# Last stage of a layer in one kernel: x1 of five chunks in SBUF, three accumulating stores, additions after most statistics, first and last chunk in halves

## The chip, the cores and the metric

One core of a Trainium2 chip. Times are device microseconds (us). The kernel before takes 1127.12 us, the median of three runs (1126.63, 1127.12 and 1130.03). An execution with the profiler on took 1121.96 us; every row below is from that one.

## The reference, cut to what matters

A layer of 4 x 1024 tokens of width 256: a state-space mixer, then a mixture of 8 experts (2 for each token) and a shared expert, each with a layer norm ahead of it, a layer norm behind it and the input added. Only the last line matters here:

```python
x = x + _layernorm(_L0_attn_ref(_layernorm(x), ...))
x = x + _layernorm(_L0_ffn_ref(_layernorm(x), ...))
```

So `out = x1 + (y - mean(y)) / sqrt(var(y) + 1e-5)`, token by token, where `x1` is what the mixer's half gave and `y` the sum of the experts' outputs.

## The kernel before, in words

The mixer runs first and leaves three arrays in HBM: `x1_dram` with x1, `xs_dram` with the normalised rows sorted by expert, and `acc_dram` with the shared expert's output. Then `experts` works through 40 slots of up to 256 rows. For each slot SyncE (SP) loads rows (`next_rows`) and weights (`load_chunk`, eight chunks; a load is skipped where the expert has not changed), TensorE (PE) multiplies, VectorE (DVE) and ScalarE (ACT) do the gate, and GpSimd (POOL) adds the slot's output rows to `acc_dram` with indirect DMAs that add in HBM (`add_y`). Slot 36 is the last of the slots that read weights from `single_ring`, whose memory lies over buffers of the mixer, `h`, `s` and `g` among them.

The **last stage** begins when every addition to `acc_dram` has landed. The 4096 tokens are cut into 8 chunks (`NC`) of 4 tiles (`TC`) of 128 tokens; a chunk is 128 partitions x 1024 numbers, 512 KB. Every chunk passes through five hands:

- SP loads it from `acc_dram` to `acc[c]` (L1382), all eight loads issued one after the other.
- DVE takes the statistics, `moments_of(c)`: four bn_stats (L1663), four bn_aggr (L1668), two small tensor_scalar (L1671, L1672).
- POOL turns the variances into `rs` (L1409, a power) and `nm` (L1411), which is `root(c)`.
- ACT normalises four tiles in place (L1580).
- x1 is added and the sum stored, in one of two ways. For an even chunk, x1 was copied to `out` in HBM long before, and POOL issues an accumulating store of `acc[c]` onto it (L1417, `add_out`). For an odd chunk, x1 was loaded to SBUF long before, into the memory of `e_both` (`x1[0]` to `x1[3]`); DVE adds it (L1678, `add_x1`) and SP stores the chunk plainly (L1386).

The copies of x1 are issued by SP between the slots 2 to 9 (`move_x1`, L1366 and L1368). Every engine has one instruction stream, so the order in which the code names things is the order in which an engine does them. DVE: statistics of chunks 0 to 3, addition of chunk 1, statistics of 4 and 5, addition of 3, statistics of 6 and 7, additions of 5 and 7. POOL: roots of 0, 1, 2, accumulating store of 0, roots 3, 4, store of 2, roots 5, 6, store of 4, root 7, store of 6. The program ends when SP has seen all stores land (L1387, L1388).

Of the kernel before, what the change touches and what calls it, by code (L numbers as in the profile page):

```python
# [12 lines left out]
P = 128  # L13
# [37 lines left out]
LEAD, BODY, REPEATS = 5, 4, 8  # L51
CW = 4 * P + D
# [15 lines left out]
def mixer(nc, x, w_e, w_s, weights, full, consts, shared, xs_dram, x1_dram, acc_dram, fill, vec, ident,  # L68
# [3 lines left out]
    with ExitStack() as ctx:  # L72
# [162 lines left out]
        x1 = [by_tile(e_flat[:, k * TC * D:(k + 1) * TC * D]) for k in range(4)]  # L235
        homes = (ring, low_d, [v[:, :, 0:W_ROW] for v in single_ring], quad(u_flat[:, R_AT:R_AT + 2 * GT * ROW]), quad(x_home[0]), quad(x_home[1]),
# [1005 lines left out]
TC = 4  # L1242
# [8 lines left out]
def experts(nc, ctx, w_s, xs_dram, acc_dram, x1_dram, out, group_expert, group_change, group_row, group_code, vec, ident, neg_half,  # L1251
# [41 lines left out]

    def slots(eng, turn, first=0):

        loop = LEAD if first <= LEAD else first
        for n in range(first, loop):
            turn(0, n)
        with eng.Fori(0, (LEAD + BODY * REPEATS - loop) // BODY) as i:
            for n in range(loop, loop + BODY):  # L1300
                turn(i, n)
        for n in range(LEAD + BODY * REPEATS, SLOTS):
            turn(0, n)

    def sync(sp):
# [21 lines left out]
        def turn(i, n):  # L1327
# [9 lines left out]
            for f in range(FC):  # L1337
# [4 lines left out]
                if f == 0 and not single(n - 1):  # L1342
                    next_rows(i, n)
# [19 lines left out]
        def others():  # L1363
            def move_x1(c):
                if c % 2 == 0:
                    sp.dma_start(token_rows(out)[c, :, :, :], token_rows(x1_dram)[c, :, :, :]).then_inc(x1_moved, 16)  # L1366
                else:
                    sp.dma_start(x1[c // 2], token_rows(x1_dram)[c, :, :, :]).then_inc(x1_moved, 16)  # L1368

            free(sp, "x1")  # L1370
            move_x1(0)
            free(sp, "tables")
            for c in range(1, NC):
                turn(0, c + 1)
                move_x1(c)
            slots(sp, turn, NC + 1)
            for par in range(2):
                sp.wait_ge(rows_loaded[par], 16 * (SLOTS // 2))
            for par in range(2):
                sp.wait_ge(y_added[par], 16 * before(0, SLOTS, adds_at[par]))  # L1380
            for c in range(NC):
                sp.dma_start(acc[c], acc_dram[c * TC * P:(c + 1) * TC * P, :].rearrange("(t p) d -> p t d", p=P)  # L1382
                             ).then_inc(acc_loaded[c], 16)
            for c in range(1, NC, 2):
                sp.wait_ge(sum_ready, c // 2 + 1)
                sp.dma_start(token_rows(out)[c, :, :, :], acc[c]).then_inc(sum_stored, 16)  # L1386
            sp.wait_ge(sum_stored, 16 * (NC // 2))  # L1387
            sp.wait_ge(out_added, 16 * (NC // 2))  # L1388
        return first_rows, first_weights, lambda: next_rows(0, 1), others

    def gpsimd(pool):
# [11 lines left out]
        def rest():  # L1403
# [15 lines left out]
            root(0)  # L1419
            root(1)  # L1420
            for c in range(2, NC):
                root(c)
                if c % 2 == 0:
                    add_out(c - 2)
            add_out(NC - 2)
# [106 lines left out]
    def scalar(act):  # L1532
# [39 lines left out]
        def rest():  # L1572
# [4 lines left out]
            for c in range(NC):  # L1577
# [4 lines left out]
                i.then_inc(normed, 1)  # L1582
        return first_hi, rest

    def vector(dve):
# [68 lines left out]
        def rest(plan_singles):  # L1654
# [5 lines left out]
            def moments_of(c):  # L1660
                dve.wait_ge(acc_loaded[c], 16)
                for t in range(TC):
                    i = nc.vector.bn_stats(st[:, c, t, :], acc[c][:, t, :])  # L1663
# [10 lines left out]
            def add_x1(c):  # L1674
                if c == 1:
                    dve.wait_ge(x1_moved, 16 * NC)
                dve.wait_ge(normed, c + 1)
                nc.vector.tensor_tensor(acc[c], acc[c], x1[c // 2], ALU.add).then_inc(sum_ready, 1)  # L1678

            for c in range(NC):  # L1680
                moments_of(c)
                if c % 2 == 1 and c > 1:
                    add_x1(c - 2)
            add_x1(NC - 1)
# [5 lines left out]
def single(n):  # L1690

    return (0 < n < LEAD + BODY * REPEATS and n % BODY == 0)
# [98 lines left out]
```

## Time and profile before

| what | us |
|---|---|
| median of three runs | 1127.12 |
| the profiled execution | 1121.96 |
| its span, first to last instruction | 1120.2 |
| TensorE's last matmul ends | 1076.1 |
| first load of the last stage issued | 1083.57 |
| its statistics begin | 1087.51 |
| last store issued | 1112.43 |

How to read it: the span is the traced part of the profiled execution; 1.76 us lie around it. Rows are given in us from the span's start. A "SPq" or "POOLq" row is the issue of a DMA, not its transfer; the transfer ends at the "landing". Busy times of one engine may lie beside those of another, and only what the last instruction waited for, directly or through others, sets the end.

### The profile page before, as it was taken

The numbers are of one execution on the slowest core, as the hardware profiler recorded it, in microseconds if no ns is written. First come the engines' busy times: TensorE is split into PE (matmuls) and PEld (weight loads), VectorE is DVE, ScalarE is ACT, GpSimd is POOL, SyncE is SP. The second block draws the span as 40 slices with busy tenths as digits, with TensorE's granted clock in tenths as the row PEclk, the third lists the DMA queues.
The fourth block names the chain that finished last, engine by engine and source line by source line (L and its number), as shares of the span: only waits on it lengthen the run. The fifth ranks groups of instructions, "written<-read, shape, count | busy, mean of one in ns | idle before, by whom it ended". The sixth has DMA issues, their size and how long they took to land.

```text
span 1120.2 us, 21911 instructions
## 1 busy us (share of the span) xinstructions
PE 1029.3 (92%) x7042; PEld 909.0 (81%) x7042; DVE 801.6 (72%) x2057; ACT 623.5 (56%) x1269; POOL 285.6 (25%) x302
## 2 busy tenths in 40 slices
PE   3889999989998999999999999999999999999940
PEld 2666677667676566799999999999999999999940
DVE  4987799889889757766666666666666666666645
ACT  6867868776876447344454444444544444444415
POOL 1133123453262173212121121211211212112125
PEclk9899999999999999999999999999999999999975
DMA  8656667786476589965563521744366812357149
GB/s 292 227 192 211 220 218 237 244 273 225 157 255 210 182 274 304 382 210 169 158 212 81 204 39 18 264 120 165 76 215 215 295 33 33 106 189 253 25 105 214
DMA packets 116521, 210.13 MB, mean 188 GB/s; under 512 B 9968, under 2 KB 75248, under 8 KB 116464
## 3 DMA queue, kind: packets, MB, share of 16 engines
q1 hardware_dynamic: 101056, 189.51, 48.7%
q0 software_dynamic: 15408, 19.93, 10.4%
q8 instruction: 27, 0.44, 0.2%
q14 instruction: 30, 0.25, 0.1%
HBM read 360.51 MB, written 86.02 MB: 399 GB/s over the span
## 4 chain that ended last, share of the span: by engine, by line
PE 76%; DVE 9%; DMA 6%; issue 3%; ACT 2%; POOL 2%; SPq 1%; DVEq 0%; ACTq 0%; POOLq 0%
PE bank L487 12%; PE bank L1451 10%; PE bank L1453 10%; PE bank L1452 10%; PE bank L1496 5%; PE bank L1498 5%; PE bank L1497 5%; PE bank L481 4%; PE bank L482 4%; PE bank L483 3%; DMA w_split<-e_both 2%; PE bank L1467 1%; PE bank L1469 1%; PE bank L1468 1%; PE bank L1437 1%
## 5 line engine op out<-in xcount | busy, mean ns | idle before, releaser
L1399 POOL DMA_INDIRECT acc_scratch<-cv,ids x71 | 111.3, 1568 | 507.6 <-DVE cv L1596 484.3
L1633 DVE TENSOR_SCALAR cv<-bank 128x256 f32<-128x256 f32 x284 | 120.5, 424 | 152.8 <-PE bank L1453 130.9
L1563 ACT ACTIVATE cv<-cv 128x256 f32<-128x256 f32 x284 | 118.4, 417 | 181.6 <-DVE cv L1633 181.6
L1451 PE MATMUL bank<-h_hi,w_both 128*128 128x256 f32 x620 | 172.6, 278 | 1.2 <-DVE cv L1636 1.0
L1453 PE MATMUL bank<-h_hi,w_both 128*128 128x256 f32 x620 | 171.9, 277 | 0.0
L1452 PE MATMUL bank<-h_hi,w_both 128*128 128x256 f32 x620 | 171.9, 277 | 0.0
L1549 ACT ACTIVATE h_lo<-cv 128x256 fp32r<-128x256 f32 x248 | 103.4, 417 | 88.3 <-DVE cv L1636 88.3
L1636 DVE TENSOR_TENSOR cv<-bank,cv 128x256 f32<-128x256 f32 x284 | 120.2, 423 | 41.1 <-ACT cv L1563 34.6
L1451 PEld LDWEIGHTS bank<-h_hi,w_both 128*128 128x128 f32 x620 | 116.6, 188 | 2.3 <-issue 1.4
L481 PE MATMUL bank<-xs_hi,w_both 128*128 128x512 f32 x224 | 98.9, 442 | 19.5 <-DVE delta L874 9.7
L1453 PEld LDWEIGHTS bank<-h_hi,w_both 128*128 128x128 f32 x620 | 116.6, 188 | 0.0
L1452 PEld LDWEIGHTS bank<-h_hi,w_both 128*128 128x128 f32 x620 | 116.5, 188 | 0.0
L1614 DVE TENSOR_TENSOR w_both<-cv,h_lo 128x256 fp32r<-128x256 f32 x248 | 103.0, 415 | 0.5 <-ACT h_lo L1549 0.5
L483 PE MATMUL bank<-xs_hi,w_both 128*128 128x512 f32 x224 | 89.2, 398 | 0.0
L482 PE MATMUL bank<-xs_lo,w_both 128*128 128x512 f32 x224 | 89.1, 398 | 0.0
L1498 PE MATMUL bank<-w_both 128*128 128x256 f32 x310 | 85.8, 277 | 0.0
L1497 PE MATMUL bank<-w_both,h_lo 128*128 128x256 f32 x310 | 85.8, 277 | 0.0
L1496 PE MATMUL bank<-w_both,h_lo 128*128 128x256 f32 x310 | 85.8, 277 | 0.0
L1222 POOL DMA_INDIRECT xs_scratch<-n,slot_now x64 | 68.4, 1069 | 61.5 <-DVE slot_now L1012 43.9
L1205 POOL TENSOR_TENSOR h_lo<-h,h_hi 128x512 fp32r<-128x512 f32 x32 | 48.6, 1524 | 114.1 <-ACT h_hi L745 114.0
L481 PEld LDWEIGHTS bank<-xs_hi,w_both 128*128 128x128 f32 x224 | 43.4, 194 | 37.3 <-DVE delta L874 14.9
L1036 DVE TENSOR_TENSOR e_both<-e_both 128x768 f32<-128x768 f32 x64 | 65.0, 1018 | 10.4 <-ACT e_both L797 10.4
(286 smaller groups left out, 2871.5 us busy)
## 6 DMA issues: line engine op xcount, KB each, us to landing
w_both<-w_split SPq DMA_DIRECT2D x150, 776.0 KB
single_ring<-w_split SPq DMA_DIRECT2D x18, 3880.0 KB
w_split<-e_both SPq DMA_DIRECT2D x128, 256.0 KB, 3.9
single_ring<-w_split SPq DMA_DIRECT2D x18, 1552.0 KB
e_both<-w_e SPq DMA_DIRECT2D x64, 384.0 KB, 3.5
h_lo<-w_split SPq DMA_DIRECT2D x30, 776.0 KB
xs_lo<-w_split SPq DMA_DIRECT2D x30, 776.0 KB
w_split<-e_both SPq DMA_DIRECT2D x64, 264.0 KB, 3.6
```

What stands on the lines that cost most here:

```text
L481: nc.tensor.matmul(out, hi, x_hi, start=first, stop=False)
L482: nc.tensor.matmul(out, hi, x_lo, start=False, stop=False)
L483: return nc.tensor.matmul(out, lo, x_hi, start=False, stop=last)
L487: return nc.tensor.matmul(out, w, x, start=first, stop=last)
L1451: nc.tensor.matmul(out, gu_hi[f][:, cols], xg_hi[:, par, c, :], start=c == 0, stop=False)
L1452: nc.tensor.matmul(out, gu_hi[f][:, cols], xg_lo[:, par, c, :], start=False, stop=False)
L1453: k = nc.tensor.matmul(out, gu_lo[f][:, cols], xg_hi[:, par, c, :], start=False, stop=c == DC - 1)
L1496: nc.tensor.matmul(out, hg_hi[f % 4][:, toks], d_hi[f], start=f == 0, stop=False)
L1497: nc.tensor.matmul(out, hg_hi[f % 4][:, toks], d_lo[f], start=False, stop=False)
L1498: k = nc.tensor.matmul(out, hg_lo[f % 4][:, toks], d_hi[f], start=False, stop=f == FC - 1)
L1633: nc.vector.tensor_scalar(half, gate_ps, CLIP, -CLIP, ALU.min, ALU.max).then_inc(clipped, 1)
L1636: nc.vector.tensor_tensor(half, up_ps, half, ALU.mult).then_inc(h_ready, 1)
```

## The change

- x1 of chunks 0, 1 and 2 is copied to `out` in HBM, x1 of chunks 3 to 7 to SBUF (`PLUS = 3`). The fifth buffer is the mixer's `g`; since slots up to 36 may read weights that lie over it, chunk 7's x1 is moved after SP's last weight load, behind a wait for slot 36.
- So three chunks (0, 1, 2) end in accumulating stores and five (3 to 7) in an addition on DVE and a plain store by SP.
- DVE's order: statistics of 0 to 5, addition of 3, statistics of 6 and 7, additions of 4, 5, 6, 7. POOL's order: roots 0, 1, 2, store of 0, roots 3, 4, store of 1, root 5, store of 2, roots 6, 7.
- Chunk 0 is loaded in two halves of two tiles; the second half counts on `rows_loaded[0]`, and DVE waits for it between the second and the third bn_stats. Chunk 7 is counted, added and stored in two halves: ACT signals after two tiles and after four.
- The last slot no longer loads rows for a slot that does not exist (`n + 1 < SLOTS`), which leaves `rows_loaded[0]` free for the above.

```diff
@@ -49,6 +49,7 @@
 NP = ((T * K + E * (P - 1)) // P - NS) // GT
 SLOTS = NP + NS
 LEAD, BODY, REPEATS = 5, 4, 8
+PLUS = 3
 CW = 4 * P + D
 MAXG = T // G + 1
 CAP = T + G
@@ -233,6 +234,7 @@
         acc += [by_tile(flat(s[:, :, :]))]
         e_flat = e_both[:, :, :, :].rearrange("p h s c -> p (h s c)")
         x1 = [by_tile(e_flat[:, k * TC * D:(k + 1) * TC * D]) for k in range(4)]
+        x1.append(by_tile(flat(g[:, :, :])))
         homes = (ring, low_d, [v[:, :, 0:W_ROW] for v in single_ring], quad(u_flat[:, R_AT:R_AT + 2 * GT * ROW]), quad(x_home[0]), quad(x_home[1]),
                  u_flat[:, R_AT + 2 * GT * ROW:R_AT + 2 * GT * ROW + DC * G].rearrange("p (c g) -> p c g", g=G),
                  cv_flat[:, 0:4 * G].rearrange("p (i g) -> p i g", g=G),
@@ -1291,6 +1293,9 @@
     h_hi_ready, h_lo_ready, y_ready = sem("e_h_hi"), sem("e_h_lo"), sem("e_y_ready")
     y_added = [sem(f"y_added{i}") for i in range(2)]
 
+    def halves(c, divided):
+        return (slice(0, TC // 2), slice(TC // 2, TC)) if c == divided else (slice(0, TC),)
+
     def slots(eng, turn, first=0):
 
         loop = LEAD if first <= LEAD else first
@@ -1339,7 +1344,7 @@
                 if f == FC - 2 and single(n - 1):
                     next_rows(i, n)
                 load_chunk(f, e, cond=new)
-                if f == 0 and not single(n - 1):
+                if f == 0 and not single(n - 1) and n + 1 < SLOTS:
                     next_rows(i, n)
                 if loads_single and f == 0:
                     e_single = sp.value_load(group_expert[0:1, bass.ds(to_come, 1)], min_val=0, max_val=E - 1)
@@ -1362,30 +1367,37 @@
 
         def others():
             def move_x1(c):
-                if c % 2 == 0:
+                if c < PLUS:
                     sp.dma_start(token_rows(out)[c, :, :, :], token_rows(x1_dram)[c, :, :, :]).then_inc(x1_moved, 16)
                 else:
-                    sp.dma_start(x1[c // 2], token_rows(x1_dram)[c, :, :, :]).then_inc(x1_moved, 16)
+                    sp.dma_start(x1[c - PLUS], token_rows(x1_dram)[c, :, :, :]).then_inc(x1_moved, 16)
 
             free(sp, "x1")
             move_x1(0)
             free(sp, "tables")
-            for c in range(1, NC):
+            for c in range(1, PLUS + 4):
                 turn(0, c + 1)
                 move_x1(c)
+            turn(0, NC)
             slots(sp, turn, NC + 1)
+            sp.wait_ge(down_done, before(0, LEAD + BODY * REPEATS, steps_at) + FC)
+            for c in range(PLUS + 4, NC):
+                move_x1(c)
             for par in range(2):
                 sp.wait_ge(rows_loaded[par], 16 * (SLOTS // 2))
             for par in range(2):
                 sp.wait_ge(y_added[par], 16 * before(0, SLOTS, adds_at[par]))
             for c in range(NC):
-                sp.dma_start(acc[c], acc_dram[c * TC * P:(c + 1) * TC * P, :].rearrange("(t p) d -> p t d", p=P)
-                             ).then_inc(acc_loaded[c], 16)
-            for c in range(1, NC, 2):
-                sp.wait_ge(sum_ready, c // 2 + 1)
-                sp.dma_start(token_rows(out)[c, :, :, :], acc[c]).then_inc(sum_stored, 16)
-            sp.wait_ge(sum_stored, 16 * (NC // 2))
-            sp.wait_ge(out_added, 16 * (NC // 2))
+                for part in halves(c, 0):
+                    done = rows_loaded[0] if part.start > 0 else acc_loaded[c]
+                    sp.dma_start(acc[c][:, part, :], acc_dram[c * TC * P:(c + 1) * TC * P, :].rearrange("(t p) d -> p t d", p=P)[:, part, :]
+                                 ).then_inc(done, 16)
+            for c in range(PLUS, NC):
+                for k, part in enumerate(halves(c, NC - 1)):
+                    sp.wait_ge(sum_ready, c - PLUS + 1 + k)
+                    sp.dma_start(token_rows(out)[c][:, part, :], acc[c][:, part, :]).then_inc(sum_stored, 16)
+            sp.wait_ge(sum_stored, 16 * (NC - PLUS + 1))
+            sp.wait_ge(out_added, 16 * PLUS)
         return first_rows, first_weights, lambda: next_rows(0, 1), others
 
     def gpsimd(pool):
@@ -1416,13 +1428,16 @@
                 pool.wait_ge(normed, c + 1)
                 nc.gpsimd.dma_start(token_rows(out)[c, :, :, :], acc[c], accum_op=ALU.add).then_inc(out_added, 16)
 
-            root(0)
-            root(1)
-            for c in range(2, NC):
+            for c in range(3):
                 root(c)
-                if c % 2 == 0:
-                    add_out(c - 2)
-            add_out(NC - 2)
+            add_out(0)
+            root(3)
+            root(4)
+            add_out(1)
+            root(5)
+            add_out(2)
+            root(6)
+            root(7)
         return rest
 
     def tensor(pe):
@@ -1579,7 +1594,8 @@
                 for t in range(TC):
                     i = nc.scalar.activation(acc[c][:, t, :], acc[c][:, t, :], ACT.Identity, bias=nm[:, c, t:t + 1],
                                              scale=rs[:, c, t:t + 1])
-                i.then_inc(normed, 1)
+                    if t in [part.stop - 1 for part in halves(c, NC - 1)]:
+                        i.then_inc(normed, 1)
         return first_hi, rest
 
     def vector(dve):
@@ -1660,6 +1676,8 @@
             def moments_of(c):
                 dve.wait_ge(acc_loaded[c], 16)
                 for t in range(TC):
+                    if c == 0 and t == TC // 2:
+                        dve.wait_ge(rows_loaded[0], 16 * (SLOTS // 2) + 16)
                     i = nc.vector.bn_stats(st[:, c, t, :], acc[c][:, t, :])
                 i.then_inc(order, 1)
                 dve.wait_ge(order, c + 1)
@@ -1672,16 +1690,19 @@
                 nc.vector.tensor_scalar(ve[:, c, :], mv[:, c, :, 1], 1.0, EPS, ALU.mult, ALU.add).then_inc(moments, 1)
 
             def add_x1(c):
-                if c == 1:
+                if c == PLUS:
                     dve.wait_ge(x1_moved, 16 * NC)
-                dve.wait_ge(normed, c + 1)
-                nc.vector.tensor_tensor(acc[c], acc[c], x1[c // 2], ALU.add).then_inc(sum_ready, 1)
-
-            for c in range(NC):
+                for k, part in enumerate(halves(c, NC - 1)):
+                    dve.wait_ge(normed, c + 1 + k)
+                    nc.vector.tensor_tensor(acc[c][:, part, :], acc[c][:, part, :], x1[c - PLUS][:, part, :], ALU.add).then_inc(sum_ready, 1)
+
+            for c in range(6):
                 moments_of(c)
-                if c % 2 == 1 and c > 1:
-                    add_x1(c - 2)
-            add_x1(NC - 1)
+            add_x1(3)
+            for c in (6, 7):
+                moments_of(c)
+            for c in range(4, NC):
+                add_x1(c)
         return seeds, first_lo, rest
 
     return sync, gpsimd, tensor, scalar, vector
```

What it moves, at three places. In the rows, `xnt`, `x_in` and `s` are the memory of `acc` (chunks 0 to 4, 5 and 6, 7), `xr` that of the statistics, `e_both` and `g` that of x1. A name in brackets is the semaphore waited for.

DVE's last rows, from the statistics of chunk 7 on, before:

```order
L1663 BN_STATS xr<-s 128x6 [waits f_loaded7]
L1663 BN_STATS xr<-s 128x6 x3
L1668 BN_AGGR xr<-xr 128x2 [waits f_order]
L1668 BN_AGGR xr<-xr 128x2 x3
L1671 TENSOR_SCALAR xr<-xr 128x4 [waits f_aggregated]
L1672 TENSOR_SCALAR xr<-xr 128x4
L1678 TENSOR_TENSOR x_in<-x_in,e_both 128x1024 [waits f_normed]
L1678 TENSOR_TENSOR s<-s,e_both 128x1024 [waits f_normed]
```

and now:

```order
L1681 BN_STATS xr<-s 128x6 [waits f_loaded7]
L1681 BN_STATS xr<-s 128x6 x3
L1686 BN_AGGR xr<-xr 128x2 [waits f_order]
L1686 BN_AGGR xr<-xr 128x2 x3
L1689 TENSOR_SCALAR xr<-xr 128x4 [waits f_aggregated]
L1690 TENSOR_SCALAR xr<-xr 128x4
L1697 TENSOR_TENSOR xnt<-xnt,e_both 128x1024 [waits f_normed]
L1697 TENSOR_TENSOR x_in<-x_in,e_both 128x1024 [waits f_normed] x2
L1697 TENSOR_TENSOR s<-s,g 128x512 [waits f_normed] x2
```

The additions of chunks 4, 5, 6 and 7 now all stand behind the statistics of chunk 7, that of 7 as two of half the size; before, only those of 5 and 7 stood there, and one addition more stood ahead of them.

POOL, from the second accumulating store to the end, before (four such stores in all):

```order
L1417 DMA out<-xnt 128x4x256 [waits f_normed]
L1409 TENSOR_TENSOR xr<-xr,neg_half 128x4 [waits f_moments]
L1411 TENSOR_TENSOR xr<-xr 128x4 [waits f_rooted]
L1409 TENSOR_TENSOR xr<-xr,neg_half 128x4 [waits f_moments]
L1411 TENSOR_TENSOR xr<-xr 128x4 [waits f_rooted]
L1417 DMA out<-xnt 128x4x256 [waits f_normed]
L1409 TENSOR_TENSOR xr<-xr,neg_half 128x4 [waits f_moments]
L1411 TENSOR_TENSOR xr<-xr 128x4 [waits f_rooted]
L1417 DMA out<-x_in 128x4x256 [waits f_normed]
```

and now (from the second of three):

```order
L1429 DMA out<-xnt 128x4x256 [waits f_normed]
L1421 TENSOR_TENSOR xr<-xr,neg_half 128x4 [waits f_moments]
L1423 TENSOR_TENSOR xr<-xr 128x4 [waits f_rooted]
L1429 DMA out<-xnt 128x4x256 [waits f_normed]
L1421 TENSOR_TENSOR xr<-xr,neg_half 128x4 [waits f_moments]
L1423 TENSOR_TENSOR xr<-xr 128x4 [waits f_rooted]
L1421 TENSOR_TENSOR xr<-xr,neg_half 128x4 [waits f_moments]
L1423 TENSOR_TENSOR xr<-xr 128x4 [waits f_rooted]
L73 UNCONDITIONAL_BRANCH
```

The roots of chunks 6 and 7 follow each other with no store's issue between them or behind them; the last accumulating store stands ahead of root 6.

SP, from the last weight load to the end, before:

```order
L1320 DMA xs_lo<-w_split 128x1552
L1382 DMA xnt<-acc_scratch 128x4x256 [waits y_added0,y_added1,x_rows_loaded1,x_rows_loaded0]
L1382 DMA xnt<-acc_scratch 128x4x256 x4
L1382 DMA x_in<-acc_scratch 128x4x256 x2
L1382 DMA s<-acc_scratch 128x4x256
L1386 DMA out<-xnt 128x4x256 [waits sum_ready] x2
L1386 DMA out<-x_in 128x4x256 [waits sum_ready]
L1386 DMA out<-s 128x4x256 [waits sum_ready]
L72 UNCONDITIONAL_BRANCH [waits out_added,sum_stored]
```

and now:

```order
L1325 DMA xs_lo<-w_split 128x1552
L1373 DMA g<-x_scratch 128x4x256 [waits e_down_done]
L1393 DMA xnt<-acc_scratch 128x2x256 [waits y_added0,y_added1,x_rows_loaded1,x_rows_loaded0]
L1393 DMA xnt<-acc_scratch 128x2x256
L1393 DMA xnt<-acc_scratch 128x4x256 x4
L1393 DMA x_in<-acc_scratch 128x4x256 x2
L1393 DMA s<-acc_scratch 128x4x256
L1398 DMA out<-xnt 128x4x256 [waits sum_ready] x2
L1398 DMA out<-x_in 128x4x256 [waits sum_ready] x2
L1398 DMA out<-s 128x2x256 [waits sum_ready] x2
L73 UNCONDITIONAL_BRANCH [waits out_added,sum_stored]
```

One load (x1 of chunk 7) stands ahead of the wait for the experts, there are nine loads in place of eight, and six stores of which the last two are halves in place of four.

## Rows read from the trace of the kernel before

**Rows 1.** The page, part 1, and of part 5 the costliest group of expert matmuls.
```profile
PE 1029.3 (92%) x7042; PEld 909.0 (81%) x7042; DVE 801.6 (72%) x2057; ACT 623.5 (56%) x1269; POOL 285.6 (25%) x302
...
L1451 PE MATMUL bank<-h_hi,w_both 128*128 128x256 f32 x620 | 172.6, 278 | 1.2 <-DVE cv L1636 1.0
```

**Rows 2.** Windows: start:end, length, busy us (instructions) of five engines, clock, DMA share, GB/s.
```profile
1040.00:1078.00 38.00, 35.84 (x313) 35.43 (x312) 23.77 (x66) 15.81 (x38) 6.45 (x5) 1.00 0.15 22
...
1090.00:1100.00 10.00, 0.00 (x0) 0.00 (x0) 9.27 (x44) 7.80 (x16) 6.74 (x10) 0.50 1.03 290
```

**Rows 3.** Chain that ended last, 1060 to 1121 us: start, length, what.
```profile
1083.57 3.92 DMA xnt<-acc_scratch
...
1106.02 1.32 POOL out L1417
...
1109.07 0.60 ACT s L1580
...
1111.17 1.23 DVE s L1678
```

**Rows 4.** SyncE's waits, 1076 to 1121 us: us in total, times, longest.
```profile
SPq L1388 <- DMA out<-x_in: 3.7, 1, 3.7
SPq L72 <- PEq L72: 2.1, 1, 2.1
SPq L72 <- DMA out<-s: 1.3, 1, 1.3
```

**Rows 5.** Timeline, 1080 to 1121 us: start, length, instruction [idle before].
```profile
1087.51 1.41 DVE L1663 BATCH_NORM_STATS2 xr<-xnt 128x6 f32<-128x256 f32 x4 [10.49 <-DMA xnt<-acc_scratch]
...
1089.62 1.40 DVE L1663 BATCH_NORM_STATS2 xr<-xnt 128x6 f32<-128x256 f32 x4
...
1098.42 2.07 ACT L1580 ACTIVATE xnt<-xnt,xr 128x256 f32<-128x256 f32 x4 [1.00 <-POOL xr L1411]
...
1099.37 1.01 POOL L1409 TENSOR_TENSOR xr<-xr,neg_half 128x4 f32<-128x4 f32 x1 [0.99 <-DVE xr L1672]
...
1101.30 1.22 DVE L1678 TENSOR_TENSOR xnt<-xnt,e_both 128x1024 f32<-128x1024 f32 x1
1101.59 1.82 POOL L1409 TENSOR_TENSOR xr<-xr,neg_half 128x4 f32<-128x4 f32 x1
1102.44 1.40 DVE L1663 BATCH_NORM_STATS2 xr<-x_in 128x6 f32<-128x256 f32 x4
...
1106.65 1.22 DVE L1678 TENSOR_TENSOR x_in<-x_in,e_both 128x1024 f32<-128x1024 f32 x1
1106.93 1.83 POOL L1409 TENSOR_TENSOR xr<-xr,neg_half 128x4 f32<-128x4 f32 x1
...
1109.06 1.33 POOL L1417 DMA_DIRECT2D out<-x_in  x1
...
1112.43 0.37 SPq L1386 DMA_DIRECT2D out<-s  x1
```

**Rows 6.** Windows, the last stage cut finer; columns as in group 2.
```profile
1085.60:1097.10 11.50, 0.00 (x0) 0.00 (x0) 8.86 (x42) 5.90 (x12) 5.10 (x8) 0.50 1.07 359
1100.00:1101.00 1.00, 0.00 (x0) 0.00 (x0) 0.85 (x6) 0.80 (x3) 0.90 (x3) 0.50 1.22 209
...
1117.00:1118.00 1.00, 0.00 (x0) 0.00 (x0) 0.00 (x0) 0.00 (x0) 0.00 (x0) 0.50 0.12 42
```

**Rows 7.** DMA issues of the whole run: KB each, median us from issue to landing.
```profile
w_split<-e_both SPq DMA_DIRECT2D x128, 256.0 KB, 3.9
...
u<-xs_scratch SPq DMA_DIRECT2D x32, 260.0 KB, 2.8
...
out<-xnt POOLq DMA_DIRECT2D x3, 512.0 KB, 6.0
...
out<-s SPq DMA_DIRECT2D x1, 512.0 KB, 5.5
```

## The prediction

> **What bounds the kernel now.** I read the page first. TensorE is busy for 92% of the span, and its costliest expert matmuls waited 1.2 us in all [rows 1], so the experts' stage is bound by TensorE and nothing in this change touches TensorE. The windows show where that ends: from 1040 to 1078 us TensorE works 35.84 us of 38, with the DMA engines at 0.15 of their time; from 1090 to 1100 us it does nothing, VectorE is busy 9.27 us of 10 and the DMA share is 1.03 [rows 2]. So the last stage is a stretch of its own, and what the change is worth is read there. Its chain begins with the first load, issued at 1083.57 and landed 3.92 us later, runs through VectorE's statistics, then through POOL, where an accumulating store's issue of 1.32 us stands in the chain, then ACT's chunk 7 and VectorE's last addition [rows 3]. That addition ends at 1111.17 + 1.23 = 1112.40, its store is issued at 1112.43 and lands 5.5 us later, at 1117.9 [rows 3, 5, 7]. SyncE's waits tell what else was late: after the issue it waits 3.7 us for the accumulating store of chunk 6, then only 1.3 us more for the plain store of chunk 7, then 2.1 us for the program's end [rows 4]. So two things end close together: the chain of engines and the transfers.
>
> **The change part by part.** The times are those of the span before; the sum is made against the profiled execution of 1121.96 us, which is 5.2 us under the median of the runs.
>
> *x1 moved early.* Eight moves stay eight; seven of them lie between the slots, as now. They are hidden by TensorE's work; without that cover one would cost 512 KB at 359 GB/s [rows 6], 1.5 us. Chunk 7's move is issued after the last weights have been, in a stretch where the DMA engines are 0.15 busy [rows 2]; its wait has nothing queued behind it but the loads of the last stage, which wait longer anyway. The dropped row load takes 260 KB off the same idle queue. All this: 0, and at worst 1.5 us if chunk 7's move met the last additions of rows, which the 0.15 speaks against.
>
> *Chunk 0 in halves.* The trace has no such pair of loads. Bounds: a load of 260 KB in the same pattern lands in 2.8 us [rows 7] against 3.92 [rows 3], so statistics could begin 1.1 us sooner; but the second half lands no sooner than the whole did, and two tiles of statistics (half of 1.41 [rows 5]) are what has been done by then: 0.7 us sooner at most. At worst a ninth issue delays everything by as much as it gives. Chunk 1 caps it as well: it lands 1.5 us (512 KB at 359 GB/s) after chunk 0, while its statistics begin 2.11 us after those of chunk 0 (1089.62 - 1087.51 [rows 5]), so VectorE can gain some 0.65 us before it waits there. I take 0.6 us, near the upper end, as both caps meet there.
>
> *VectorE's order, without that 0.6.* Six chunks at 2.11 us end at 1087.51 + 12.66 = 1100.17. The addition of chunk 3 waits for ACT, which has its four tiles done at 1098.42 + 2.07 = 1100.49 [rows 5]; that is a new wait of 0.3 us, and behind it stand the statistics of 6 and 7. An addition takes 1.22 us, with 1.14 from its start to the next instruction (1102.44 - 1101.30 [rows 5]). So chunks 6 and 7 are done at 1100.49 + 1.14 + 4.22 = 1105.85; before, it was 1106.65 [rows 5]: 0.8 us sooner, one addition less the wait. Then the additions of 4 and 5 run at once and end at 1108.2.
>
> *POOL's root of chunk 7.* No accumulating store's issue (1.33 us, [rows 5]) stands around it any more. But a root beside an addition is not 1.01 us long: those of chunks 5 and 7 take 1.82 and 1.83 us, and both end 0.89 us after the addition beside them (1103.41 after 1102.52, 1108.76 after 1107.87 [rows 5]). So I let it wait for both additions: it ends at 1108.2 + 0.9 = 1109.1, and ACT begins 0.3 us later, as it did before (1109.07 after 1108.76), at 1109.4: no sooner than now. The bound on the other side is a root held by neither, done 1.01 us after the statistics, 2.2 us sooner. The addition of 6 waits for ACT's chunk 6: root 5 is held by the addition of 3 to 1102.6, 0.3 for the product, 1.33 for the store's issue, 1.01 and 0.3 for root 6, 2.07 on ACT: 1107.6, which is before 1108.2. It ends at 1109.3, hidden beside ACT.
>
> *Chunk 7 in halves.* ACT has two tiles at 1110.45 and four at 1111.5. The first half's addition and store run beside the second half; the second addition takes 0.6 us and its store is issued at 1112.15, and 1111.55 with the 0.6 of chunk 0: 0.9 us before 1112.43. A half is 256 KB. Its landing is bounded by 3.9 us (a store of 256 KB in the middle of the run) and 5.5 us (512 KB, now, behind an accumulating store) [rows 7]. I take 4.25, nearer the first, since no accumulating store is under way by then, and a little more than 3.9 for the stores queued ahead. It lands at 1115.8, against 1117.9.
>
> *The transfers.* They must fit too. The last accumulating store is issued when root 5 is out, at 1102.9 - 0.6 = 1102.3, and lands 6.0 us later [rows 7], at 1108.3; before, the last was issued at 1109.06 [rows 5]. The stores of 4 to 7, 2.1 MB, can be issued from 1106.5 on. From 1108.3 on at the 359 GB/s of the loads [rows 6] they take 5.8 us and are out at 1114.1; the records of the last window show the transfers done 0.8 us before the landing (0.12 of 1 us busy after 1117.0 [rows 6], landing at 1117.9), so 1114.9. The chain of engines is the later one.
>
> Sum: 1117.9 - 1115.8 = **2.1 us faster**, 1119.9 for the profiled execution, **1125.0 us** for the median. The bounds move it between 0.2 us (the third rival below) and 3.0 us, where the transfers' 1114.9 would set the end.
>
> **The rivals.** *The roots slip between the additions.* Root 7 might wait for the addition of 4 alone: it ends at 1108.0, ACT runs from 1108.3 to 1110.4, and VectorE, held up once by the root, has additions 5, 6 and both halves done at 1111.5 - 0.6 = 1110.9. That lands 0.6 us sooner than my forecast, 1124.4. For it: a root needs one pause on VectorE's side; against it: the next addition is already waiting when one ends, as the starts 0.08 us ahead of the end show. The Trainium skill's page "SBUF — State Buffer", section "Who interferes with whom", says that an operation of VectorE with two inputs in SBUF and a GpSimd operation that reads SBUF exclude each other, for one whole instruction, whichever began first; the 0.89 us agree, and by that rule this rival is the one that comes.
>
> *The plain stores flood the queue* (slower than before). Five plain stores now lie in the last 12 us, four of them in the last 8. With an accumulating store under way the slice at 1100 us shows 209 GB/s in place of 359 [rows 6]. Were 2.1 MB to go at 209, they would need 10.0 us from 1108.3, and land 0.8 us after that, at 1119.1: 1.2 us slower, 1128.3. It decides below 239 GB/s (2.1 MB in the 8.8 us up to 1117.1). For it: the DMA share is over 1 through the stage. Against it: the last accumulating store moves 6.8 us forward and is gone by then. The Trainium skill's page "DMA: Bandwidth & Descriptors", section "Queues, rings and completion order", has an engine take turns between its queues, packet by packet, so that a plain store would share with an accumulating one and not wait behind it; that slice cannot tell the two apart.
>
> *The change doesn't do what it says.* If chunk 0's halves gain nothing and the last half still lands in 5.5 us, the end is 1112.15 + 5.5 = 1117.65, 0.25 us sooner: 1126.9. For it: the root of 7 is no sooner in my own sum, and every row on a landing in this stage is 5.5 or 6.0.
>
> **How the numbers follow.** Chances: the forecast 0.5, the roots between the additions 0.2, nothing gained 0.18, the flood 0.12. All four lie within 0.3% of the median, 3.4 us, which is about what a measurement of this kernel can tell from no change: the three runs shown lie that far apart. So "faster by over 0.3%" needs the gain and a favourable median: 0.2 of the forecast, 0.25 of the first rival, a little of the third, 0.17 in all; "slower by over 0.3%" needs an unfavourable one, 0.2 of the flood and 0.1 of the third, 0.05 with the rest; 0.78 for the middle. The range takes in 1124.4 and 1128.3; below 1124.4 I leave 2.4 us, because the profiled execution shows that this program also runs 5 us under its median: 1122.0 to 1128.3.
>
> **What would show it.** Right: statistics that begin 0.6 to 1.1 us sooner after the first load's issue, with a gap between the second and third bn_stats; one addition between chunks 5 and 6 behind a short wait; a root of chunk 7 of some 2 to 3 us; the last accumulating store landing by 1109 and the last half 4 to 4.5 us after its issue. Wrong: a root of chunk 7 of 1.0 us, a slice after 1109 at 200 GB/s, a second half of chunk 0 that lands later than 1087.5, or a last half that takes over 5 us.

## The result, and the profile after

The changed kernel takes 1123.84 us, the median of 18 runs, against 1127.24 us for 18 runs of the kernel before: 3.4 us less. The two medians give a ratio of 0.997; the ratio on record, over all the runs, is 0.995, with a 95% interval of 0.9931 to 0.997. The profiled execution took 1119.92 us and its span is 1118.2 us; those of before were 1121.96 and 1120.2.

The page of the kernel after, in the parts that answer [rows 1]: TensorE and the experts' matmuls are unchanged.

```profile
PE 1028.9 (92%) x7042; PEld 908.4 (81%) x7042; DVE 804.3 (72%) x2059; ACT 624.6 (56%) x1269; POOL 285.3 (26%) x301
...
L1466 PE MATMUL bank<-h_hi,w_both 128*128 128x256 f32 x620 | 172.4, 278 | 1.3 <-DVE cv L1652 0.5
```

The stage after TensorE's end, in the timeline (start, length, instruction, idle time before it). It answers [rows 5]; x2, x6 and the like count instructions merged into one row:

```profile
1085.70 3.18 SPq L1393 DMA_DIRECT2D xnt<-acc_scratch  x6
1088.37 1.45 DVE L1681 BATCH_NORM_STATS2 xr<-xnt 128x6 f32<-128x256 f32 x4 [9.12 <-DMA xnt<-acc_scratch]
...
1091.86 1.41 DVE L1681 BATCH_NORM_STATS2 xr<-xnt 128x6 f32<-128x256 f32 x4 [1.25 <-DMA xnt<-acc_scratch]
...
1105.26 1.32 POOL L1429 DMA_DIRECT2D out<-xnt  x1
...
1106.11 1.40 DVE L1681 BATCH_NORM_STATS2 xr<-s 128x6 f32<-128x256 f32 x4
...
1108.21 1.22 DVE L1697 TENSOR_TENSOR xnt<-xnt,e_both 128x1024 f32<-128x1024 f32 x1
1108.39 1.91 POOL L1421 TENSOR_TENSOR xr<-xr,neg_half 128x4 f32<-128x4 f32 x1 [0.46 <-DVE xr L1690]
1109.35 2.35 DVE L1697 TENSOR_TENSOR x_in<-x_in,e_both 128x1024 f32<-128x1024 f32 x2
...
1112.51 1.81 SPq L1398 DMA_DIRECT2D out<-s  x2
1112.77 0.69 DVE L1697 TENSOR_TENSOR s<-s,g 128x512 f32<-128x512 f32 x1 [0.29 <-ACT s L1595]
```

The two profiled executions reached the last stage at different times, so I count from the issue of its first load: 1083.57 before, 1085.70 after. From there to the end of the span it was 36.6 us before and is 32.5 us now, 4.1 us less. The statistics of chunk 1 begin at +6.16 (before +6.05 [rows 5]), those of chunk 7 at +20.4 (before +21.0), and the last addition ends at +27.8 (before +28.8 [rows 3]). The row of before for chunk 7's statistics:

```profile
1104.55 1.40 DVE L1663 BATCH_NORM_STATS2 xr<-s 128x6 f32<-128x256 f32 x4
```

SyncE's waits (us in total, times, longest), which answer [rows 4]:

```profile
SPq L73 <- DMA out<-s: 3.4, 1, 3.4
...
SPq L73 <- PEq L73: 0.2, 1, 0.2
```

The store of chunk 7 is now the last one that SyncE sees, and then the end comes 0.2 us later. Before, the end came 2.1 us later [rows 4]. The rows of the closing line of the program (the `with` on whose exit it ends) tell why: its instructions on each engine's queue, with count, length in ns (least, median, most) and start. The line behind them is the landing of the last accumulating store, in us from its issue. First the kernel before:

```profile
L72 POOLq EVENT_SEMAPHORE  x2: 17/17/17, 1120.0 to 1120.1; - x2
...
L72 POOLq DRAIN  x1: 10957/10957/10957, 1109.0 to 1109.0; - x1
...
L72 SPq COMPARE_BRANCH  x1: 38/38/38, 1117.9 to 1117.9; - x1
...
DMA to landing us min/median/max: 7.5/7.5/7.5
```

Behind POOL's last instruction stands a drain of its queue. It began at 1109.0 and took 10.96 us, to 1120.0; only then did POOL release the others, and the span ended at 1120.2. SyncE had passed its stores at 1117.9. The last accumulating store, issued at 1109.06, had landed 7.5 us later, at 1116.6: the drain ended 3.4 us behind that. So it is not enough that SyncE has seen all stores land, which I had given as the end of the program in the description of the kernel before. Now the kernel after:

```profile
L73 POOLq EVENT_SEMAPHORE  x2: 17/17/17, 1118.0 to 1118.1; - x2
...
L73 POOLq DRAIN  x1: 5385/5385/5385, 1110.3 to 1110.3; - x1
...
L73 SPq COMPARE_BRANCH  x1: 38/38/38, 1117.8 to 1117.8; - x1
...
DMA to landing us min/median/max: 7.1/7.1/7.1
```

The drain ends at 1110.3 + 5.4 = 1115.7, again 3.3 us after the last accumulating store (issued at 1105.26, landed 7.1 us later, at 1112.4), and SyncE's stores are done only at 1117.8. The end follows the later of the two, so both had to move: POOL's drain ended at +36.4 and ends at +30.0, the last plain store was seen at +34.3 and is seen at +32.1. The drain out of the way gives 1.9 us of the 4.1, the plain store the other 2.2. Of these, some 1.1 us are its earlier issue (+28.9, now +27.8) and 1.2 us its shorter way from issue to landing (5.5 us for the whole chunk, now 4.3 for the second half).

### The profile page after: what moved, and what is told of

Same layout as the page of the kernel before. It is cut to its first block, busy times and chain, and to the rows that moved or that the text cites. A ratio compares the mean times of both kernels' runs of the same rounds, so it can differ in the third digit from the quotient of the medians.

```text
span 1118.2 us, 21908 instructions
## 1 busy us (share of the span) xinstructions
PE 1028.9 (92%) x7042; PEld 908.4 (81%) x7042; DVE 804.3 (72%) x2059; ACT 624.6 (56%) x1269; POOL 285.3 (26%) x301
## 4 chain that ended last, share of the span: by engine, by line
PE 78%; DVE 10%; DMA 4%; issue 3%; ACT 2%; POOL 1%; SPq 1%; another core or an unknown queue 1%; DVEq 0%; ACTq 0%; POOLq 0%
PE bank L489 12%; PE bank L1466 10%; PE bank L1468 10%; PE bank L1467 10%; PE bank L1511 5%; PE bank L1513 5%; PE bank L1512 5%; PE bank L483 4%; PE bank L484 4%; PE bank L485 4%; DMA w_split<-e_both 2%; PE bank L1482 2%; PE bank L1484 1%; PE bank L1483 1%; DVE a_cum L899 1%
```

## Experiments

Theory: the program also waits until POOL's queue is drained, and that is over some 3.4 us after the last accumulating store has landed; the change moved that store 5.9 us forward in the stage (issue at +25.5, now +19.6), and this is what it gained most from. Rival: the wait at the end belonged to one execution, and the gain lies in the bytes or in the chain of engines. The time of a whole execution scatters by several us, since the mixer does: the first expert matmul comes between 462.2 and 474.7 us in the thirteen profiles, while the experts take 601.6 to 606.2 us in all of them (604.0 and 602.7 before, 601.6 and 602.8 after). So each run is read from the first load of the last stage, and the table below has all of them.

**The last accumulating store later.** The edit of POOL's order:

```diff
             root(5)
-            add_out(2)
             root(6)
             root(7)
+            add_out(2)
```

> The changed kernel with its third accumulating store (chunk 2) issued behind the root of chunk 7 in place of ahead of the root of chunk 6. Counted from the issue of the last stage's first load to the end of the span, the kernel before took 36.6 us and the changed one 32.5. Theory (drain): the program also has to wait until POOL's queue is drained, some 3.4 us after the last accumulating store has landed; that store is then issued at about +25, lands at +31 to +32.5, and the span ends at +34.5 to +36, with POOL's drain as the last thing. Rival (transfers): the same bytes move, the last plain store lands as before or up to 0.5 us later, and the span ends at +32.5 to +33.2.

Ratio to the kernel before 1.0014, interval 0.9987 to 1.0041: the gain is gone. The stage took 38.7 us. The closing line of this kernel:

```profile
L73 POOLq DRAIN  x1: 12547/12547/12547, 1119.4 to 1119.4; - x1
...
L73 SPq COMPARE_BRANCH  x1: 38/38/38, 1130.0 to 1130.0; - x1
```

The drain runs from 1119.4 to 1131.9, and SyncE was through at 1130.0: POOL ends it again, by 1.9 us. The stage is 2.7 us longer than the theory allowed, since the accumulating store took 9.1 us to land beside four plain ones, where I had reckoned with 6 to 7.5, and chunk 1 came 1 us later than in the first profile. The plain stores beside it suffer too: the two halves of chunk 7 landed 7.6 and 7.7 us after their issue, where the changed kernel's second half took 4.3.

**One accumulating store fewer, in the kernel before.**

```diff
-            sp.wait_ge(out_added, 16 * (NC // 2))
+            sp.wait_ge(out_added, 16 * (NC // 2 - 1))
...
-            add_out(NC - 2)
```

> The kernel before without chunk 6's accumulating store: the normalised part of chunk 6 is left out of the output, everything else stays. Theory (drain): chunk 4's accumulating store is then the last one, it lands at about +28.4 and the drain is over at about +32; the last plain store lands at +33.3 to +34.4 and the span ends 0.3 us after it: 33.6 to 34.7 in place of 36.6. Rival (the 2.1 us at the end belong to every run): the span ends 2 us after the last plain store has landed, at +35.3 to +36.5.

Ratio 0.9941, interval 0.9908 to 0.9974, stage 32.3 us. The closing line of this kernel, and behind it the landing of its last plain store:

```profile
L72 POOLq DRAIN  x1: 6689/6689/6689, 1123.3 to 1123.3; - x1
...
L72 SPq COMPARE_BRANCH  x1: 38/38/38, 1129.9 to 1129.9; - x1
...
DMA to landing us min/median/max: 2.9/2.9/2.9
```

The drain ended at 1123.3 + 6.7 = 1130.0, +32.0 as expected, and SyncE's stores at 1129.9: the two meet, and the 2.1 us are gone. The plain store landed 1.4 us sooner than the earliest that I expected, 2.9 us after its issue at +28.95, with no accumulating store under way. In the kernel before, the same store was issued at +28.9 and took 5.5 us beside chunk 6's accumulating store. So that store set the end twice: through the drain behind it, and by holding up the plain store beside it.

**The halves, one at a time.** Chunk 0 whole:

```diff
-                for part in halves(c, 0):
+                for part in halves(c, NC):
...
-                    if c == 0 and t == TC // 2:
-                        dve.wait_ge(rows_loaded[0], 16 * (SLOTS // 2) + 16)
```

> The changed kernel with chunk 0 loaded whole. Theory: the halves gave nothing, since the loads behind them land later; statistics of chunk 0 begin at +3.9 in place of +2.7 but those of chunk 1 at +6.05 in place of +6.16, and the span ends at +32.2 to +32.7, as with halves (+32.5). Rival (my step of 0.6 us): everything from chunk 1 on is 0.6 us later, the end at +33.1.

Chunk 7 whole, in the additions, the stores and on ACT:

```diff
-                for k, part in enumerate(halves(c, NC - 1)):
+                for k, part in enumerate(halves(c, NC)):
```

> The changed kernel with chunk 7 normalised, added and stored whole. Theory: the last addition takes 1.23 us in place of 0.69 and its store of 512 KB lands in 4.5 to 5.5 us in place of 4.3: the end at +33.2 to +34.2 in place of +32.5. Rival (transfers are the bound): the stores queue up anyway, and the end stays within 0.3 us of +32.5.

Ratios 0.9964 (0.9941 to 0.9987) and 0.9976 (0.9953 to 0.9998), stages 33.1 and 32.8 us. Without chunk 7's halves the last store is issued 0.6 us after the second half was, and seen 0.3 us later: they are worth little, as the rival had it. With chunk 0 whole the stage has the rival's length, but not by its mechanism: chunk 1's statistics began at +6.26, 0.1 us later than with halves in the first profile, not 0.6, and the second half of chunk 7 took 4.8 us to land, not 4.3. So the stage alone does not decide on chunk 0. The changed kernel once more:

> The changed kernel once more. All theories: the same order of ends, with POOL's drain over 2 us before the end of the span, and a last stage of 32.5 us give or take 0.5, which tells how well one profile's stage repeats.

It took 33.9 us, not 32.5 give or take 0.5, though POOL's drain ended 2.1 us ahead of SyncE's stores, as expected. The difference lies in the second load. Here is the timeline with chunk 0 whole:

```profile
1093.43 2.93 SPq L1393 DMA_DIRECT2D xnt<-acc_scratch  x5
...
1097.58 1.41 DVE L1679 BATCH_NORM_STATS2 xr<-xnt 128x6 f32<-128x256 f32 x4 [10.65 <-DMA xnt<-acc_scratch]
...
1099.69 1.40 DVE L1679 BATCH_NORM_STATS2 xr<-xnt 128x6 f32<-128x256 f32 x4
```

And that of the repeated changed kernel:

```profile
1089.62 3.33 SPq L1393 DMA_DIRECT2D xnt<-acc_scratch  x6
1092.38 1.44 DVE L1681 BATCH_NORM_STATS2 xr<-xnt 128x6 f32<-128x256 f32 x4 [9.28 <-DMA xnt<-acc_scratch]
...
1097.34 1.41 DVE L1681 BATCH_NORM_STATS2 xr<-xnt 128x6 f32<-128x256 f32 x4 [2.74 <-DMA xnt<-acc_scratch]
```

With a whole chunk VectorE begins 4.15 us after the first issue and goes on to chunk 1 without a wait. With halves it begins at 2.76, but waits 2.74 us for chunk 1, whose statistics begin at +7.72. In five profiles in which chunk 0 alone is in halves they begin at +6.16, +6.23, +6.99, +7.17 and +7.72, in five with whole loads at +6.05 to +6.26. The windows of the changed kernel show it from the DMA's side (columns as in [rows 2], the last is GB/s; the last two rows are for later):

```profile
1088.25:1088.50 0.25, 0.00 (x0) 0.00 (x0) 0.14 (x1) 0.00 (x0) 0.00 (x0) 0.50 1.04 369
1088.50:1088.75 0.25, 0.00 (x0) 0.00 (x0) 0.25 (x2) 0.00 (x0) 0.00 (x0) 0.50 0.62 103
1088.75:1089.00 0.25, 0.00 (x0) 0.00 (x0) 0.25 (x2) 0.00 (x0) 0.00 (x0) 0.50 0.65 29
1089.00:1089.25 0.25, 0.00 (x0) 0.00 (x0) 0.25 (x2) 0.00 (x0) 0.00 (x0) 0.50 0.52 53
1089.25:1089.50 0.25, 0.00 (x0) 0.00 (x0) 0.25 (x2) 0.00 (x0) 0.00 (x0) 0.50 0.73 164
1090.00:1091.00 1.00, 0.00 (x0) 0.00 (x0) 0.58 (x6) 0.00 (x0) 0.30 (x1) 0.50 1.07 360
1112.00:1113.00 1.00, 0.00 (x0) 0.00 (x0) 0.71 (x2) 0.73 (x2) 0.00 (x0) 0.50 1.10 389
1116.00:1117.00 1.00, 0.00 (x0) 0.00 (x0) 0.00 (x0) 0.00 (x0) 0.00 (x0) 0.50 1.01 353
```

The first half has landed by 1088.37, and from 1088.50 on the rate falls to 103, 29 and 53 GB/s before it is back at 360, where with whole chunks the loads went at 359 on average [rows 6]. That this gap lies between the last data of the two halves and the first of chunk 1 is my reading; the rows do not name the load that a rate belongs to.

**More halves.** All loads in halves:

```diff
-                for part in halves(c, 0):
+                for part in halves(c, c):
...
-                dve.wait_ge(acc_loaded[c], 16)
+                dve.wait_ge(acc_loaded[c], 32 if c > 0 else 16)
```

> The changed kernel with all eight chunks loaded in halves of 256 KB (of chunks 1 to 7 both halves are waited for together). Theory (the halves of chunk 0 drain the queue before chunk 1's data flows, so VectorE waits 1.25 us for chunk 1): with small loads throughout the data flow on without that gap, chunk 1 lands by about +4.8, its statistics begin at +4.8 to +5.2 in place of +6.16, and all of VectorE's chain is up to 1.2 us sooner; the end of the span at +31.3 to +32.0. Rival (each issue costs its half microsecond and 16 issues are slower than 9): later chunks wait for their loads and the end is at or behind +32.5.

With `halves(c, c if c < 2 else NC)` in the first line, and both halves waited for in chunk 1 alone, only chunks 0 and 1 are in halves:

> The changed kernel with chunks 0 and 1 loaded in halves (both halves of chunk 1 are waited for together). Theory: chunk 1 lands by about +4.8, and the gap in the data moves to chunk 2, which lands at about +7.3 where VectorE would want it at +6.9: the chain gains 0.5 to 1.0 us, the end at +31.5 to +32.0. Rival: the tenth issue delays all loads behind it, VectorE waits for chunk 2 until +8.3 as in the changed kernel, end at +32.3 to +32.8.

Stages of 32.1 us each, ratios 0.9959 (0.9932 to 0.9986) and 0.9976 (0.9944 to 1.0007). The ends came 0.1 us after the latest that the theories had, and chunk 1 not as early as they had it: the gap got smaller and did not go. The timeline with all loads in halves:

```profile
1088.18 5.11 SPq L1393 DMA_DIRECT2D xnt<-acc_scratch  x10
1090.85 1.45 DVE L1681 BATCH_NORM_STATS2 xr<-xnt 128x6 f32<-128x256 f32 x4 [9.17 <-DMA xnt<-acc_scratch]
...
1094.08 1.40 DVE L1681 BATCH_NORM_STATS2 xr<-xnt 128x6 f32<-128x256 f32 x4 [0.99 <-DMA xnt<-acc_scratch]
...
1096.30 1.41 DVE L1681 BATCH_NORM_STATS2 xr<-xnt 128x6 f32<-128x256 f32 x4
```

Chunk 1 was expected at +4.8 and its statistics began at +5.9: 0.25 us sooner than with whole loads, for 16 issues in place of 8.

**Four accumulating stores, but early.** `PLUS = 4`, and this order on POOL and VectorE (the lines that it replaces, and the place of the moves on SP, are left out here):

```diff
+            for c in range(PLUS):
+                add_out(c)
+                root(c + 3)
+            root(7)
...
+            for c in range(NC):
+                moments_of(c)
+            for c in range(PLUS, NC):
+                add_x1(c)
```

> The changed kernel with four accumulating stores again (chunks 0 to 3, x1 of 4 to 7 in SBUF), but all of them issued before the root of chunk 6 or 7 and with all additions behind the statistics of chunk 7. Theory (what counts is when the last accumulating store lands, not how many there are): the fourth is issued at about +20.5, lands at +27 to +28, POOL is drained at +30.5 to +31.5, and the last plain store sets the end: +31.5 to +32.8. Rival (the number counts: an accumulating store takes 3.8 us of all DMA engines where a plain one takes 1.5): the end 1.5 to 2.5 us later than the changed kernel's, +34 to +35.

Ratio 0.9965, interval 0.994 to 0.9989, stage 32.9 us with chunk 1 at +7.0: 0.1 us over the theory's range and far from the rival's. A fourth accumulating store does not bring the loss back. Then the same without any halves, and the kernel before once more beside it:

> Four accumulating stores (chunks 0 to 3, the last issued ahead of the root of chunk 7), four additions behind the statistics of chunk 7, and no halves at either end: of the change only the place of the accumulating stores and of the additions is left. Theory (the place is what counts): statistics of chunk 1 at +6.0 to +6.3 without a wait, POOL drained by +31, the last plain store sets the end at +32.0 to +32.8; ratio to the kernel before 0.994 to 0.998. Rival (three stores and the halves carry the gain): +34 to +35, ratio 0.998 to 1.0.

> The kernel before once more. Theory (drain): the last plain store lands 2 us before the end, POOL's drain ends 3.3 to 3.4 us after chunk 6's accumulating store has landed and is the last thing; the stage takes 36.6 us give or take 0.5, and VectorE does not wait for chunk 1. Rival: the 2.1 us at the end were a chance of one execution and are 0.2 here, the stage 34.5 to 35.

The kernel before repeats: 36.5 us, 2.1 us of wait at the end, the drain ended 3.4 us after the landing. Without halves and with four accumulating stores the stage is 32.4 us, ratio 0.9969 (0.9943 to 0.9995). Its closing line, and the landing of chunk 7's plain store:

```profile
L73 POOLq DRAIN  x1: 5213/5213/5213, 1114.8 to 1114.8; - x1
...
L73 SPq COMPARE_BRANCH  x1: 38/38/38, 1122.1 to 1122.1; - x1
...
DMA to landing us min/median/max: 2.9/2.9/2.9
```

The drain is over at 1114.8 + 5.2 = 1120.0, SyncE's stores at 1122.1. So the order of POOL and VectorE alone, with the number of stores as before, shortens the stage by 4.2 us. Its last plain store was issued at +29.0, no sooner than before (+28.9), and yet landed 2.9 us later in place of 5.5, since the last accumulating store had landed at +26.4: this gain lies in the landings and the drain, not in a quicker chain of engines. Last, this order with all loads and chunk 7 in halves:

> Four accumulating stores as in the run with four, all eight loads in halves, chunk 7 added and stored in halves: the shortest pieces seen so far put together. Theory: statistics of chunk 1 at +5.9 and 25.9 us from there to the end of the span, +31.5 to +32.2, shorter than the changed kernel's +32.5 and +33.9. Rival: the transfers are the bound and it ends where the others do, +32.3 to +33.

32.5 us, ratio 0.9954 (0.9932 to 0.9975): it ends where the others do, which is the rival's figure. Whether the transfers are what holds it there is not shown: VectorE waited 2.2 us for ACT's chunk 6 in this run. No version is measurably faster than the changed kernel.

All profiles, in us from the issue of the first load of the stage:

| kernel | chunk 1's statistics | last accumulating store lands | POOL drained | SyncE sees its stores | end |
|---|---|---|---|---|---|
| before | 6.05 | 33.0 | 36.4 | 34.3 | 36.6 |
| before, again | 6.14 | 32.9 | 36.2 | 34.2 | 36.5 |
| before without chunk 6's store | 6.14 | 28.6 | 32.0 | 31.9 | 32.3 |
| changed | 6.16 | 26.7 | 30.0 | 32.1 | 32.5 |
| changed, again | 7.72 | 28.0 | 31.4 | 33.5 | 33.9 |
| last accumulating store late | 7.17 | 35.0 | 38.4 | 36.5 | 38.7 |
| chunk 0 whole | 6.26 | 27.2 | 30.6 | 32.7 | 33.1 |
| chunk 7 whole | 6.23 | 26.9 | 30.2 | 32.4 | 32.8 |
| all loads in halves | 5.90 | 26.3 | 29.7 | 31.7 | 32.1 |
| two chunks in halves | 6.07 | 26.3 | 29.7 | 31.7 | 32.1 |
| four stores | 6.99 | 27.1 | 30.5 | 32.6 | 32.9 |
| four stores, no halves | 6.09 | 26.4 | 29.9 | 32.0 | 32.4 |
| four stores, all halves | 6.33 | 26.7 | 30.1 | 32.1 | 32.5 |

In every line the end is 0.2 to 0.4 us after the later of the two columns ahead of it, and POOL is drained 3.3 to 3.5 us after the landing. Counted from that store's issue, the drain ends after 9.4 to 12.5 us, so it goes by the landing and is no fixed time behind the issue. The rival of the start fails in each part: the wait at the end is there again in the repeated kernel before, and four accumulating stores with the same bytes, and with a last plain store issued no sooner, give the gain as well.

## Why the prediction was wrong

The forecast was 2.1 us and no measurable difference; the kernel is faster, by 3.4 us in the medians and 0.5% in the ratio, with an interval that ends below 1. The step that failed stands in the first part, on what bounds the kernel: "then 2.1 us for the program's end". I took SyncE's last wait for a fixed price on both sides of the sum. It was the wait for POOL's drain, so before the change the end was set by the last accumulating store, not by chunk 7's plain store, and 1.9 us more went when that store moved forward. The trace of before had its landing (7.5 us after 1109.06; my rows show the 3.7 us of SyncE's wait for it [rows 4]), and I had even forecast the new one (1108.3, the issue 6.8 us forward), but asked only whether it was in the way of the plain stores.

The rest, by the prediction's own steps, in us from the first load's issue:

- **The landing of the last store:** forecast +32.2, seen at +32.1. The 2.1 us were 2.2. The size was right by luck, through two errors that cancel: VectorE was through with chunk 7's statistics 0.8 us later than forecast (the halves of chunk 0), and ACT's chunk 7 followed 1.1 us sooner behind them (root 7 waited for one addition, not two).
- **Chunk 0 in halves:** forecast 0.6 us sooner from chunk 1 on; it was 0.1 us later in the first profile and 0.7 us later in the mean of five. VectorE did begin sooner, at +2.67 in place of +3.94, but lost it again in the wait for chunk 1. I had capped the gain by the time at which chunk 1 landed behind a whole chunk, and left a later landing to the worst case.
- **VectorE's order:** the short wait for ACT's chunk 3 is there: the addition begins 0.5 us after the instruction ahead of it (1102.86 after 1102.35), where it is 0.07 us for chunk 4 (1108.21 after 1108.14), so the wait is 0.4 us, forecast 0.3. From the statistics of chunk 1 to those of chunk 7 it was 14.9 us before and is 14.25 now: 0.7 us gained, forecast 0.8.
- **Root 7:** forecast to wait for both additions, ending 0.9 us after the second. It ended at 1108.39 + 1.91 = 1110.30, 0.87 us after the first (1108.21 + 1.22): the first rival. That is also the rule of the Trainium skill's page "SBUF — State Buffer", section "Who interferes with whom", by which it waits for one whole instruction. But the next addition, from 1109.35 on, was not held up in its turn, as that rival had it: the two additions behind it took 2.35 us, as they do alone (1.14 + 1.22). In that direction the trace does not show the rule.
- **Chunk 7 in halves:** the second half landed 4.3 us after its issue, forecast 4.25. As the run without halves shows, the whole chunk's store would have landed almost as soon (0.3 us later).
- **The last accumulating store:** forecast to land at +24.7, 6.0 us after its issue; it was issued 0.8 us later than forecast, took 7.1 us, and landed at +26.7. That cost nothing, since the drain was over 2.1 us ahead of the plain stores even so.
- **The transfers and the flood:** the last plain stores went at 389 and 353 GB/s in the windows shown above. Nothing was flooded; with the accumulating store late, where the halves took 7.6 us, the plain stores were held up as that rival feared.
- **The moves of x1 between the slots:** no effect seen; the experts' stage is as long as before.

Not settled: the ratio of 0.995 would be 5.6 us, its interval 3.4 to 7.8, while the medians lie 3.4 us apart. The last stage gives 4.1 us in the first pair of profiles and 3.4 in the mean of two each, which agrees with the medians and lies at the near end of the interval. Nothing else that changed shows in the profiles, and whole executions scatter too much for these runs to tell whether anything is missing. What POOL does in the 3.4 us between the landing and the end of its drain, no row shows.

## What to carry to other kernels

A constant at the end of a span is a wait like any other: before it is put down as fixed, look up in the rows of the closing line which engine it waits for. Where POOL issues DMAs near the end, as here, its last one sets a time of its own, its landing and then the drain, and it slows the plain stores beside it; so issue it early and let plain stores by SyncE come last. Cutting the first load in two to start sooner helps only if the second load does not come later for it; read the landing of the load behind.

## What the runs showed of the hardware that was not expected

POOL's drain at the end of the program ended 3.3 to 3.5 us after the landing of POOL's last accumulating store in all thirteen profiles, wherever that store lay (landing between +26.3 and +35.0). In the changed kernel's first profile the first load of the stage, of 256 KB, landed 2.6 us after its issue, where one of 512 KB took 3.9 [rows 3], but behind the two small ones the rate fell to between 29 and 103 GB/s for 0.75 us, and chunk 1's statistics began mostly later than behind one large load (+6.16 to +7.72 in five profiles, against +6.05 to +6.26). An accumulating store of 512 KB took 5.5 to 7.6 us to land in the other runs, but 9.1 us beside four plain stores. And a plain store of 512 KB, issued at +28.9 to +29.0 in each case, took 5.5 and 5.2 us beside an accumulating one, and 2.9 us in both kernels in which none was under way.
